# A two-layer transformer on one core: the order of work in the seam behind the first attention

## Chip, cores, metric

The kernel runs on one core of a Trainium2 chip, in one launch. The time is the device time of that launch in microseconds (us). The engines of a core are TensorE (PE), VectorE (DVE), ScalarE (ACT), GpSimd (POOL) and SyncE (SP). Each works through its own list of instructions in order, and they wait for each other by semaphores that are written out by hand.

## What is computed

Two layers over 2 x 1024 tokens of 512 features, all in float32. Each layer adds an attention branch and a feed-forward branch to its input, both fed by the same layer norm. Cut to what matters here:

```python
xn = layernorm(x)                                        # x: (2, 1024, 512)
x = x + attn0(xn) + ffn0(xn)                             # 32 heads of 16, full softmax; base + 8 low-rank experts
xn = layernorm(x)
x = x + attn1(xn) + ffn1(xn)

def attn1(x):                                            # 32 heads of 16, causal
    q, k, v = (heads(x @ W.T + b) for W, b in ...)
    return softmax(mask(q @ k.T / 4)) @ v @ Wo.T + bo

def ffn1(x):                                             # weights looked up from 4-bit and 8-bit codes
    return where(norm(x) > 64, x @ w8.T, x @ w4.T) + bias
```

## The kernel before

The kernel has four large stages, one after the other on TensorE: front(0), attention(0), front(1), attention(1). A front works on four chunks of 512 tokens. For each chunk it turns the normalised rows xn into columns (turn_rows on TensorE, `turned` on ScalarE), then makes eight tiles of queries and keys (ot 0 to 7, each 128 features x 512 tokens), four value tiles (t 0 to 3, each 128 tokens) and four feed-forward tiles y. In front(1) every product is done in split numbers for precision: a weight is kept as a rounded high part (hi) and the rest (lo), and so are the tokens (xnt_hi by ScalarE, xnt_lo by VectorE in turned_rest). One product is then 12 matmuls (parts_product, L1417): hi x hi, hi x lo and lo x hi for four slices of 128. In front(1) a tile y takes two products, one with w4 and one with w8.

The splits of layer 1's weights are GpSimd's work (`split`: a cast, L699, and a subtraction, L701; each adds one to s_split, and TensorE waits for s_split to reach twice the number of splits it needs). The order before: w4 and w8 in step 0 of attention(0), the eight tiles of query and key weights in its last step, and the value weights (wv, all four slices at once) behind the last step, after the last values are weighed. Then a memset (L851) puts ones into the value tile vt, which adds to s_ones, and SyncE's first store of front(1) waits for it.

A tile of queries or keys leaves its bank in two halves: ScalarE (L950, waits until the store of the tile before the last one is done, semaphores qk_out0 and qk_out1), then VectorE (L1245, adds to qk_lo), then SyncE stores it (L545). TensorE may run two tiles ahead. Value tiles go through VectorE (L1275, adds to v_used) and SyncE (L553), tiles y through ScalarE (L973), VectorE (L1296, L1299) and SyncE (L565).

In chunk i of front(1), between ot 2 and ot 3, TensorE also projects the attention's output for chunk i + 1 (project_tile, L1405, four tiles of 128 tokens), and VectorE adds the residual (mix, L1065). For this, VectorE multiplies the context with the reciprocal denominators (`context`, L1056), which GpSimd loads ahead (context_loads L479, reciprocal_loads L489), together with the rows of the residual (row_loads, L500). Then VectorE takes the statistics of the next chunk (L1113, and eight operations on 128 x 4 numbers, L1120 to L1127), ScalarE the square root (`deviation`, L899), and VectorE normalises (L1132, L1137). GpSimd adds the bias sum to a copy of the rows (`residual`, L717, four additions of 128 x 512).

attention(0) runs 16 steps of four heads, each with 16 groups: a half of the queries (512) and a tile of 128 keys. For a group, TensorE makes four score tiles (transposed_scores, L1753), ScalarE their exponentials (L992), and two groups later TensorE weighs the values (weigh_values, L1775). Five banks hold scores at the end, so TensorE can be five score tiles ahead of ScalarE. A finished half of a step is copied to cx by ScalarE (`evacuate`, L882), and GpSimd stores it (context_store, L775 and L778). The last step also projects chunk 0 and prepares it (opening: statistics and normalise; then turn_rows and turned).

Step numbers count from 0, so the last step is 15. The name START is a base value of all semaphores, 2; TT is 4, KT is 4, QKT is 8, P_RING is 3, PV_LAG is 2.

## Time and profile before

| | before |
| --- | --- |
| three runs, us | 1987.0, 1993.04, 1995.57 (median 1993.04) |
| profiled execution, us | 1987.44 |
| its span, first to last instruction, us | 1985.7 |
| TensorE matmuls busy, us | 1908.3 (96%) |
| VectorE busy, us | 1335.9 (67%) |
| ScalarE busy, us | 977.5 (49%) |
| GpSimd busy, us | 464.9 (23%) |
| mean granted clock of TensorE | 0.972 |

In a profile of this kind all times are microseconds from the first instruction, of one profiled execution. Busy times of an engine leave out register, branch and semaphore instructions and the issuing of DMAs from SyncE. The granted clock is that share of TensorE's full 2.4 GHz that it was given; it has two levels, 1.00 and 0.50. A view of waits names the instruction that waited and the one whose end released it. A timeline lists instructions in order of time. "L1753" is line 1753 of the kernel.

### The profile page before, as it was taken

To read this page: it belongs to the slowest core of one execution; us is meant where nothing else is said; L and a number is where in the kernel's file an instruction comes from. 1 tells how busy PE (TensorE), PEld (TensorE's weight loads), DVE (VectorE), ACT (ScalarE), POOL (GpSimd) and SP (SyncE) were. 2 spreads that over 40 slices of the span, in tenths; PEclk is the share of its full clock that TensorE was granted. 3 is DMA by queue.
4 is the path that set the end of the run, shared out by engine and by line. 5 is a ranking of instruction groups with operands and counts; after the bars stand their busy time and mean duration, and the time that the engine had idled before them with its cause. 6 is when DMAs were issued, how large, how long until landed. Compare 5 with 4: busy or idle time off the path is not lost.

```text
span 1985.7 us, 28056 instructions
## 1 busy us (share of the span) xinstructions
PE 1908.3 (96%) x10800; PEld 901.3 (45%) x10800; DVE 1335.9 (67%) x1726; ACT 977.5 (49%) x1913; POOL 464.9 (23%) x707
## 2 busy tenths in 40 slices
PE   6999999999999999999999988999999999999999
PEld 4443434333333333333333347667555555555533
DVE  4674654658899999999998133333447888888822
ACT  1110101106788888887887631111205777777741
POOL 2111111013111121121122530110103344444440
PEclk9999999997999999999999989999998999999989
DMA  6646573443244333345331133534255455567444
GB/s 219 174 140 174 149 190 96 135 111 52 50 75 68 53 53 51 52 73 92 72 74 54 52 98 129 173 104 146 90 125 92 84 90 89 94 102 138 99 117 152
DMA packets 152269, 207.59 MB, mean 105 GB/s; under 512 B 25960, under 2 KB 96584, under 8 KB 150088
## 3 DMA queue, kind: packets, MB, share of 16 engines
q1 hardware_dynamic: 121048, 145.19, 32.8%
q0 software_dynamic: 29600, 60.33, 12.3%
q8 instruction: 85, 1.39, 0.3%
q10 hardware_dynamic: 1488, 0.29, 0.1%
q14 instruction: 48, 0.39, 0.1%
HBM read 131.25 MB, written 73.40 MB: 103 GB/s over the span
## 4 chain that ended last, share of the span: by engine, by line
PE 86%; DVE 6%; DMA 4%; issue 1%; ACT 1%; POOL 1%; ACTq 0%; DVEq 0%; POOLq 0%
PE bank L1775 19%; PE pair L1707 19%; PE pair L1405 15%; PE bank L1753 11%; PE pair L1417 8%; PE bank L1405 6%; DVE mx L1324 4%; PE bank L1417 2%; PE pair L1423 2%; DMA q_parts<-arena 2%; PE pair L1571 1%; PE bank L1432 1%; DMA bqk<-in_bqk 1%; DMA bd4s<-in_bd 1%; DMA res<-arena 1%
## 5 line engine op out<-in xcount | busy, mean ns | idle before, releaser
L1324 DVE TENSOR_REDUCE mx<-pair 128x2 f32<-128x1024 f32 (+2 forms) x840 | 893.6, 1105 | 126.3 <-PE pair L1707 65.9
L992 ACT ACTIVATE arena<-bank 128x512 f32<-128x512 f32 (+1 forms) x1084 | 564.0, 589 | 205.6 <-PE bank L1753 200.0
L992 ACT ACTIVATE prx<-bank 128x512 f32<-128x512 f32 (+1 forms) x539 | 285.0, 587 | 85.9 <-PE bank L1753 84.8
L775 POOL DMA_DIRECT2D ctx<-cx x256 | 125.5, 497 | 553.8 <-ACT cx L882 552.7
L1753 PE MATMUL bank<-qst_first,kst_first 50*128 50x512 f32 (+2 forms) x628 | 234.0, 452 | 5.2 <-ACT prx L992 5.2
L1753 PE MATMUL bank<-qst_third,kst_third 50*128 50x512 f32 (+3 forms) x560 | 202.2, 439 | 2.3 <-ACT arena L992 1.8
L1775 PE MATMUL bank<-arena 128*32 128x512 f32 (+3 forms) x1680 | 203.7, 567 | 0.7 <-ACT cx L882 0.6
L1753 PE MATMUL bank<-qst_second,kst_second 50*128 50x512 f32 (+3 forms) x560 | 202.3, 436 | 0.0
L950 ACT ACTIVATE arena<-pair,bqk 128x512 fp32r<-128x512 f32 x64 | 44.1, 688 | 312.4 <-PE pair L1405 169.9
L1707 PE MATMUL pair<-kst_second,qst_second 48*128 48x512 f32 (+3 forms) x560 | 188.8, 444 | 7.0 <-DVE mx L1324 6.8
L1707 PE MATMUL pair<-kst_third,qst_third 48*128 48x512 f32 (+3 forms) x560 | 179.3, 425 | 3.8 <-DVE mx L1324 3.6
L1707 PE MATMUL pair<-kst_first,qst_first 48*128 48x512 f32 (+3 forms) x560 | 177.2, 420 | 2.9 <-DVE mx L1324 2.7
L1707 PEld LDWEIGHTS pair<-kst_second,qst_second 48*128 48x128 f32 x560 | 90.7, 198 | 130.1 <-DVE mx L1324 120.2
L1707 PEld LDWEIGHTS pair<-kst_third,qst_third 48*128 48x128 f32 x560 | 86.2, 187 | 129.0 <-DVE mx L1324 118.3
L1707 PEld LDWEIGHTS pair<-kst_first,qst_first 48*128 48x128 f32 x560 | 84.7, 185 | 126.5 <-DVE mx L1324 115.0
L1753 PEld LDWEIGHTS bank<-qst_first,kst_first 50*128 50x128 f32 x628 | 107.0, 194 | 58.8 <-ACT arena L992 30.6
L1405 PE MATMUL pair<-arena,wqkv 128*128 128x512 f32 x256 | 126.9, 635 | 0.0
L1753 PEld LDWEIGHTS bank<-qst_third,kst_third 50*128 50x128 f32 x560 | 91.7, 185 | 44.6 <-ACT arena L992 24.9
L1753 PEld LDWEIGHTS bank<-qst_second,kst_second 50*128 50x128 f32 x560 | 92.0, 184 | 33.0 <-ACT arena L992 21.5
L1423 PE MATMUL pair<-upb,halfb 64*128 64x128 bf16 x960 | 104.6, 225 | 0.0
L1405 PE MATMUL pair<-wo,arena 128*128 128x512 f32 x224 | 104.4, 603 | 0.0
L1245 DVE SCALAR_TENSOR_TENSOR arena<-pair,bqk,arena 128x512 fp32r<-128x512 f32 x64 | 47.9, 749 | 82.7 <-ACT arena L950 82.6
(189 smaller groups left out, 2371.4 us busy)
## 6 DMA issues: line engine op xcount, KB each, us to landing
q_parts<-arena SPq DMA_DIRECT2D x32, 512.0 KB, 3.1
k_parts<-arena SPq DMA_DIRECT2D x32, 512.0 KB, 3.1
v_ones<-arena SPq DMA_DIRECT2D x32, 512.0 KB, 3.6
arena<-v_ones SPq DMA_DIRECT2D x22, 512.0 KB, 9.0
qst_first<-q_parts SPq DMA_DIRECT2D x72, 128.0 KB, 4.1
kst_first<-k_parts SPq DMA_DIRECT2D x72, 128.0 KB, 6.6
wo<-code_halves POOLq DMA_DIRECT2D x8, 1024.0 KB, 6.4
prx<-code_halves POOLq DMA_DIRECT2D x8, 1024.0 KB, 5.6
```

Source lines behind the costliest of these rows:

```text
L775: pool.dma_start(ctxd[l][it * QUAD * HD + j * HD:it * QUAD * HD + (j + 1) * HD, cols], cx[32 * j:32 * j + HD, qh]).then_inc(S[f"cx_out{qh} ...
L950: act.activation(qsr[l][:, ot % 2, 0], banks[4 + ot % 2], ACT.Identity, bias=bqk[:, l, ot:ot + 1])\
L992: act.activation(o, banks[ring_use(l, score_place(l, 4 * n + k))[0]][:, off:], ACT.Exp, scale=SCALE)\
L1245: dve.scalar_tensor_tensor(out=qsr[l][:, a, 1], in0=banks[4 + a], scalar=bqk[:, l, ot:ot + 1], in1=qs[l][:, a, 0], op0=ALU.add, op1=ALU.su ...
L1324: ins = dve.reduce_max(mx[:, it % 2, half, 2 * side:2 * side + 2, qt:qt + 1], pair[n % 2][:, :, at:at + w], AX)
L1405: last = pe.matmul(o, a, b, start=start and n == 0, stop=stop and n == len(pairs) - 1)
L1417: last = pe.matmul(o, x, y, start=n == 0, stop=n == len(pairs) - 1)
L1423: last = pe.matmul(o, halfb[r:r + ROWS, a], of[r:r + ROWS, a], start=False, stop=a == 1)
L1432: ins = pe.matmul(o[:, 0:n], qst[l][st][r:r + SROWS, j, qt * P:(qt + 1) * P], kst[l][st][r:r + SROWS, j, k0:k0 + n], start=True, stop=not ...
L1707: ins = pe.matmul(pair[n % 2][:, j, at:at + w], qst[l][st][r:r + SROWS, j, qt * P:(qt + 1) * P], kst[l][st][r:r + SROWS, j, half * CHUNK:h ...
L1753: ins = pe.matmul(banks[ring_use(l, i)[0]][:, at:at + CHUNK - off], kst[l][st][r:r + BROWS, j, kt * P:(kt + 1) * P], qst[l][st][r:r + BROW ...
L1775: ins = pe.matmul(banks[PV_BANK][VW * j:VW * (j + 1), off:], vst[l][it % NSTAGE][:, kt, VW * j:VW * (j + 1)], prs[n % P_RING][:, j, at:at ...
```

## The change

Six moves, all around the end of attention(0) and in the first three chunks of front(1):

- Root: ScalarE's `deviation(1, 0)` goes from behind group 253's exponentials to behind the last ones; the last copies of cx (`evacuate`) go ahead of `turned(1, 0)`. On TensorE the last two weigh_values go ahead of `turn_rows(1, 0)`.
- Residual: GpSimd's `residual(1, 0)` waits until the four row tiles of chunk 0 are normalised (semaphore xn).
- Values' weights: wv is split in the last step, behind the key weights, in four pieces, no more behind the last weigh_values.
- w8: its split leaves step 0 and is done in chunk 0 of front(1), in four pieces, when the eight query and key tiles of chunk 0 have left their banks (qk_lo). TensorE waits for it ahead of the second product of the first tile y.
- Places: w8_hi and wv_hi change places (w8_hi to prx, the third buffer of exponentials; wv_hi to wo[:, 1]).
- Loads: GpSimd's context and reciprocal loads now wait until value tiles have left their banks (v_used): those for chunk 2 behind chunk 0's, those for chunk 3 behind chunk 1's.

The splits' numbers on s_split change with their order.

```diff
--- before.py
+++ after.py
@@ -384,7 +384,7 @@
 
         xnt_hi, xnt_lo = (rounded(n, at, [P, KT, CHUNK]) for n, at in (("xnt_hi", xnt_at), ("xnt_lo", xlo_at)))
         w4_hi, w8_hi, wv_hi = (rounded(n, at, [P, KT, DIM]) for n, at in
-                               (("w4_hi", rbp_at), ("w8_hi", wo_at + 4 * KT * DIM), ("wv_hi", prx_at)))
+                               (("w4_hi", rbp_at), ("w8_hi", prx_at), ("wv_hi", wo_at + 4 * KT * DIM)))
         w4_lo, w8_lo = (rounded(n, at, [P, KT, DIM]) for n, at in (("w4_lo", w4_at), ("w8_lo", w8_at)))
         homes = [spare_at + 4 * CHUNK * n for n in range(KT)] + [wrl_at, lb_at, qwt_at, rb_at]
         wqk_hi = [rounded(f"wqk_hi{ot}", at, [P, KT, P]) for ot, at in enumerate(homes)]
@@ -703,7 +703,7 @@
             def split_qk(ot):
 
                 cols = slice(ot * P, (ot + 1) * P)
-                split(2 + ot, wqk_hi[ot][:, :, :], wqkv[:, :, cols], wqkv_lo[:, :, cols])
+                split(1 + ot, wqk_hi[ot][:, :, :], wqkv[:, :, cols], wqkv_lo[:, :, cols])
 
             def residual(l, i):
 
@@ -727,7 +727,12 @@
 
             def front(l):
                 for i in range(CHUNKS):
+                    if l and i == 1:
+                        pool.wait_ge(F[1]["qk_lo"], START + QKT)
+                        for k in range(KT):
+                            split(1 + QKT + KT + k, w8_hi[:, k], w8[:, k], w8_lo[:, k])
                     if 0 < i < CHUNKS - 1 and l:
+                        pool.wait_ge(F[1]["v_used"], START + TT * i)
                         context_loads(pool, l, i + 1)
                         reciprocal_loads(pool, l, i + 1)
                     if i or l == 0:
@@ -800,8 +805,7 @@
                     context_store(it, 0)
                     if it == 0 and l == 0:
                         pool.wait_ge(D["wt_used"], START + 2 * KT)
-                        for n, (hi, w, lo) in enumerate(((w4_hi, w4, w4_lo), (w8_hi, w8, w8_lo))):
-                            split(n, hi[:, :, :], w[:, :, :], lo[:, :, :])
+                        split(0, w4_hi[:, :, :], w4[:, :, :], w4_lo[:, :, :])
                     if it == last - 1 and l == 0:
 
                         pool.wait_ge(S["pv_done"], START + nb * it)
@@ -833,6 +837,8 @@
                 if l == 0:
                     for ot in range(QKT // 2, QKT):
                         split_qk(ot)
+                    for k in range(KT):
+                        split(1 + QKT + k, wv_hi[:, k], wqkv[:, k, 2 * DIM:], wqkv_lo[:, k, 2 * DIM:])
                 context_store(last, 0)
                 denominators(last - 1, 1)
                 denominators(last, 0)
@@ -840,14 +846,13 @@
                 if l == 0:
                     context_loads(pool, 1, 1)
                     reciprocal_loads(pool, 1, 1)
+                    pool.wait_ge(F[1]["xn"], START + TT)
                     residual(1, 0)
                     row_loads(pool, 1, 1)
                 reciprocal_store(last, 0)
                 context_store(last, 1)
                 if l == 0:
                     pool.wait_ge(S["pv_done"], START + nb * STEPS)
-                    cols = slice(2 * DIM, 3 * DIM)
-                    split(2 + QKT, wv_hi[:, :, :], wqkv[:, :, cols], wqkv_lo[:, :, cols])
                     pool.memset(vt[:, :, :, HD:], 1.0).then_inc(s_ones, 1)
                     pool.wait_ge(S["cx_out1"], 5 * DMA * STEPS)
                     pool.dma_start(dni[:, 1], dense(dend[l], last, 1)).then_inc(S["den1"], DMA)
@@ -1007,12 +1012,12 @@
                     evacuate(n - PV_LAG)
                     exponential(n, 2)
                     exponential(n, 3)
-                    if l == 0 and n == nb * STEPS - 3:
-                        deviation(1, 0)
+                if l == 0:
+                    deviation(1, 0)
+                for n in range(nb * STEPS - PV_LAG, nb * STEPS):
+                    evacuate(n)
                 if l == 0:
                     turned(1, 0)
-                for n in range(nb * STEPS - PV_LAG, nb * STEPS):
-                    evacuate(n)
 
             front(0)
             attention(0)
@@ -1617,7 +1622,7 @@
                         pe.wait_ge(S["qk_lo"], START + (n - 1 if ot >= 2 else QKT * i))
                         if l:
                             if i == 0:
-                                pe.wait_ge(s_split, 2 * (3 + ot))
+                                pe.wait_ge(s_split, 2 * (2 + ot))
                             if ot < 2:
                                 pe.wait_ge(S["xlo"], START + TT * i + (ot + 1 if i else TT - 1 + ot))
                             parts_product(banks[4 + ot % 2], parts(wqk_hi[ot], wqkv_lo[:, :, ot * P:(ot + 1) * P]), every_tok,
@@ -1656,7 +1661,7 @@
                                 pe.wait_ge(A[0]["a_used"], START + len(SIDE_UNITS) // 2)
                         if l:
                             if i == 0 and t == 0:
-                                pe.wait_ge(s_split, 2 * (3 + QKT))
+                                pe.wait_ge(s_split, 2 * (1 + QKT + KT))
                             parts_product(banks[6 + t % 2], parts(wv_hi, wqkv_lo[:, :, 2 * DIM:]), split_tok(t), True, {},
                                           between).then_inc(S["v"], 1)
                         else:
@@ -1680,6 +1685,8 @@
                         else:
                             lo, hi = (6, 7) if t % 2 == 0 else (2, 3)
                             parts_product(banks[lo], parts(w4_hi, w4_lo), split_tok(t), True, {}, between)
+                            if i == 0 and t == 0:
+                                pe.wait_ge(s_split, 2 * (1 + QKT + 2 * KT))
                             parts_product(banks[hi], parts(w8_hi, w8_lo), split_tok(t), True, {}).then_inc(S["y"], 1)
 
                 for i in range(CHUNKS - 1):
@@ -1806,10 +1813,10 @@
                             pe.wait_ge(S["a_used"], START + first + per * (STEPS - 1))
                         if i == 0 or l:
                             project_tile(l + 1, i, t, i == 0)
+                for n in range(total - PV_LAG, total):
+                    weigh_values(n)
                 if l == 0:
                     turn_rows(1, 0)
-                for n in range(total - PV_LAG, total):
-                    weigh_values(n)
 
             pe.wait_ge(s_cst, 2 * DMA)
             front(0)
```

## Rows read from the trace of the kernel before

**Rows 1.** Waits of TensorE, 1130 to 1260 us: who waited for whom, total, times, longest.

```profile
PE bank L1753 <- ACT prx L992: 4.7, 1, 4.7
PE pair L1417 <- DVE arena L1245: 3.2, 1, 3.2
PE bank L1405 <- DVE arena L1065: 2.7, 1, 2.7
```

**Rows 2.** Timeline of ScalarE: start, duration, line, out and in, count, [idle before, releaser].

```profile
1139.88 1.21 ACT L992 ACTIVATE arena<-pair 128x512 f32<-128x512 f32 x2
1140.84 0.75 ACT L992 ACTIVATE arena<-bank 128x512 f32<-128x512 f32 x1
1141.60 1.28 ACT L899 ACT_TABLE_LOAD   x1
1144.73 0.30 ACT L899 ACTIVATE std<-mv,eps_col 128x4 f32<-128x4 f32 x1 [1.85 <-DVE mv L1127]
```

**Rows 3.** Timeline of VectorE, the seam and the end of chunk 0's tiles.

```profile
1139.07 3.88 DVE L1122 TENSOR_TENSOR mv<-stats 128x4 f32<-128x4 f32 x1
...
1145.28 1.91 DVE L1137 TENSOR_SCALAR arena<-arena,mv,rstd 128x512 f32<-128x512 f32 x4
...
1155.17 0.69 DVE L1165 TENSOR_TENSOR xnt_lo<-pair,xnt_hi 128x512 fp32r<-128x512 f32 x1 [1.11 <-ACT xnt_hi L882]
...
1203.54 0.75 DVE L1245 SCALAR_TENSOR_TENSOR arena<-pair,bqk,arena 128x512 fp32r<-128x512 f32 x1 [3.24 <-ACT arena L950]
...
1206.39 0.16 DVE L1120 TENSOR_TENSOR mv<-stats 128x4 f32<-128x4 f32 x1
...
1208.56 0.69 DVE L1275 TENSOR_TENSOR arena<-pair,bv 128x512 f32<-128x512 f32 x1 [1.12 <-PE pair L1417]
```

**Rows 4.** Timeline of GpSimd, from the last step to chunk 0.

```profile
1105.93 0.62 POOL L699 CAST wqk_hi<-wqkv 128x512 fp32r<-128x512 f32 x1
...
1129.85 1.96 POOL L775 DMA_DIRECT2D ctx<-cx  x4 [16.22 <-ACT cx L882]
...
1139.12 5.01 POOL L717 TENSOR_TENSOR arena<-arena,rb 128x512 f32<-128x512 f32 x4
...
1170.80 0.95 POOL L851 MEMSET arena<- 128x1024 f32 x1
...
1185.77 0.78 POOL L479 DMA_DIRECT2D arena<-ctx  x1
```

**Rows 5.** Timeline of TensorE: the transposes and the first product of front(1).

```profile
1150.73 1.97 PE L1531 MATMUL pair<-cst,arena 128*128 128x128 f32 x8
...
1158.81 1.21 PE L1417 MATMUL pair<-xnt_hi,wqk_hi 128*128 128x512 f32 x4
```

**Rows 6.** Windows of 1 us: busy per engine (instructions), granted clock, DMA share, GB/s.

```profile
1145.00:1146.00 1.00, 0.00 (x0) 0.00 (x0) 0.90 (x3) 0.98 (x2) 0.00 (x0) 0.53 1.06 180
...
1200.00:1201.00 1.00, 1.00 (x4) 0.79 (x3) 0.29 (x1) 0.00 (x0) 0.00 (x0) 0.50 0.97 361
```

**Rows 7.** The chain that ended last, merged, 1150 to 1400 us: start, duration, what.

```profile
1184.04 2.79 PE pair L1417 x12
...
1188.36 8.39 DMA q_parts<-arena
...
1215.01 5.87 PE pair L1417 x24
...
1263.10 2.79 PE pair L1417 x12
...
1293.72 5.86 PE pair L1417 x24
...
1328.05 13.73 PE bank L1405 x32
1341.78 25.11 PE pair L1417 x108
...
1367.65 5.86 PE pair L1417 x24
```

## The prediction

> **What bounds the kernel now.** I read the page first: TensorE is busy nearly throughout, so time is won only where it stands still or runs at its lower clock. Second, the waits of TensorE between 1130 and 1260 us, around the seam between the first attention and the second front [rows 1]. The reader should see three stalls there: 4.7 us that end with an exponential on ScalarE, 3.2 us with the low part of a query or key tile on VectorE (L1245), 2.7 us with a residual addition on VectorE (L1065). Third, the timelines tell what stood behind each.
>
> The first stall: ScalarE has finished the exponentials of group 253 (of 0 to 255), loads the square root's table and waits for the variance until 1144.73 [rows 2]. The variance is late because VectorE's 128x4 additions were held: L1122 took 3.88 us where one of the same shape (L1120) takes 0.16 [rows 3], just while GpSimd ran residual(1, 0), 5.01 us from 1139.12 [rows 4]. During the stall the granted clock falls to half (0.53 in the microsecond from 1145) [rows 6], 1.2 of 2.4 GHz.
>
> The second: a query tile's store took 8.39 us (from 1188.36) [rows 7], as GpSimd had issued the context and reciprocal loads of chunk 2 from 1185.77 [rows 4] and both use the same DMA engines. The staging buffer's halves were not free, so ScalarE, VectorE and then TensorE waited, and the clock then read 0.50 at 1200 [rows 6]. The third: SyncE's first store waits for the ones in vt. GpSimd's memset for them ended only at 1171.75 [rows 4], behind the split of the values' weights; so query tile 2 was late, and mix(1, 1) behind it.
>
> **The change part by part.**
>
> Part A, the seam up to the end of query tile 2. The square root moves behind the last eight exponentials, residual(1, 0) behind the normalised rows, and TensorE's last two weigh_values ahead of the transposes. Two exponentials start 0.96 us apart and the next behind them (1139.88, 1140.84) [rows 2], 0.48 each. Eight more from 1141.3 end at 1145.2, and TensorE's scores for them fit between. VectorE's variance now runs while GpSimd stands: eight operations of 0.16 (L1120) [rows 3] in place of some 6 us, ready near 1140 and no longer waited for. Then the table load 1.28 and the square root 0.30 [rows 2] end at 1146.8; after 0.2 for the reciprocal, normalising starts at 1147.05 (1145.28 before, 1.91 us for four tiles [rows 3]). The first row tile comes at 1147.6, so the transposes start there instead of at 1150.73 [rows 5]. What no row shows is the way from there to the first product without the two weigh_values between. From the transposes' start to the end of the third remainder (xnt_lo), which the product needs, it was 5.1 us here (1150.73 to 1155.17 + 0.69 [rows 3, 5]), at half clock: the high end. The low end halves the two pairs of transposes (1.97 us a pair [rows 5]): 3.1. I take 5.1, a row of the same two banks and waits: the product starts at 1152.7 instead of 1158.81 [rows 5]. Note that weigh_values, which covered the remainders before, now runs earlier and covers nothing: TensorE idles some 3 us in pieces between 1146.4 and 1152.7.
>
> Whether the clock falls again for that isn't shown. One spell of low clock cost 1.9 us in chunk 0 (part C). The bounds are none and two of them; I count one, as the pieces add up to about the 3.2 us gap that brought a spell there. Three products of 2.79 us (as the one from 1184.04 [rows 7]) plus 1.9 end at 1163.0; before, 1158.81 + 8.4 = 1167.2. **A = 4.2**, bounds 2.3 (two spells) and 8.1 (way of 3.1, no spell).
>
> Part B, the projection. The values' weights are split in the last step instead, in four pieces of a cast and a subtraction. Four of the same size for the keys ran from 1105.93 until GpSimd fell idle at 1129.85 - 16.22 = 1113.6 [rows 4]: 7.7 us. The new ones lie in that idle 16.22. If that cover were gone, context_store(15, 0) and the denominators behind it on GpSimd would be late by what sticks out, and VectorE's mix with them. Freed of the split, GpSimd goes from normalised rows (1149.0) through the residual (5.0), the row load, the reciprocals' store and five context stores (some 4 us of issuing) and the memset (0.95 [rows 4]) to 1159, instead of 1171.75. The stores of tiles 0 and 1 land near 1163, when ScalarE needs the buffer for tile 2. The row load is issued near 1154.5, some 7 us later than before; even 11 us, as chunk 2's loads took beside stores (1185.77 to the store's end at 1196.75 [rows 4, 7]), land it at 1165.5, and mix takes it up at 1166. So the 2.7 us stall goes, and the four projections take 13.73 us as in chunk 2 (from 1328.05) instead of 16.8 (1167.2 to 1184.04) [rows 7]. **B = 3.1**, bounds 0 (ones as late as before) and 3.1.
>
> Part C, the loads of chunk 2. They now wait for v_used of chunk 0 and so run beside the feed-forward products, whose stores come two products apart. Chunk 0 went from 1184.04 to its first feed-forward product at 1215.01, 30.97 us; chunk 2, which issues no such loads, from 1341.78 to 1367.65, 25.87 [rows 7], with the same products. **C = 5.1**, of it 3.2 stall and 1.9 clock; bounds 0 and 5.1. Chunk 1's projections, which need the loads, start at 1263.10 - 13.7 [rows 7], 34 us after v_used, so 11 us are covered. Behind the new waits on GpSimd stand residual(1, 1) and row_loads(1, 2); these need chunk 0's y tiles anyway, which come after v_used, so nobody waits longer.
>
> Part D, w8's split, moved from step 0 into chunk 0 behind qk_lo 8, again 7.7 us. TensorE wants w8 with the second feed-forward product, 1215.01 + 2.8, while qk_lo 8 came at 1203.54 + 0.75 [rows 3, 7]: 13.5 us, so the new wait on s_split costs nothing unless the split sticks out by 5.8. But L1122 shows what GpSimd's reads do to VectorE [rows 3, 4]. The split falls upon the statistics of chunk 1 (from 1206.39), and the value tiles queue behind them on VectorE. If they get through only at the split's end, 1212.0, value tile 1 is taken up at 1212.2 instead of 1208.56 [rows 3], the product of tile 3, into the same bank, runs from 1212.95 to 1215.75, its addition to 1216.5, and the first feed-forward product starts 1.6 late. At the other end VectorE slips between and loses nothing; the worst is 3.5, with one spell of low clock. I take the held case, as L1122's row does. **D = -1.6**, bounds -3.5 and 0. Step 0 is rid of a split that no one waited for: 0.
>
> The Trainium skill (SBUF — State Buffer, section Who interferes with whom) says that a VectorE instruction with two SBUF inputs and a GpSimd instruction that reads SBUF exclude each other for a whole instruction, while VectorE with at most one SBUF input goes free. L1122's row agrees on who is held, but its 3.88 us span three of GpSimd's four additions, not one. The rule speaks against part D: the statistics read SBUF alone, while step 0's reductions read PSUM. With VectorE held for one instruction at a time, D would be nearer to 0 and the sum up to 1.6 larger.
>
> Part E, the loads of chunk 3, now behind v_used of chunk 1, which went from 1263.10 to 1293.72 [rows 7], 30.62 us against chunk 2's 25.87. **E = 4.75**, bounds 0 and 4.75. The swap of places (w8_hi to prx, wv_hi to wo) costs nothing: prx is free once the values are weighed, wo[:, 1] since the look-ups.
>
> **Sum**: 4.2 + 3.1 + 5.1 - 1.6 + 4.75 = 15.55 us. The profiled execution took 1987.44 (span 1985.7) and would take 1971.9. The median of the three runs stands 5.6 above it, at 1993.04; with the gain taken from that: **1977.5**.
>
> **The rivals.**
>
> 1. The store stalls stay: it is not the loads that delay the stores, or something else collides with them. C and E go: 4.2 + 3.1 - 1.6 = 5.7, time 1987.3. For it: my yardstick, chunk 2, is one chunk. Against: it issues a reload behind each store and still has no stall.
>
> 2. The seam gains nothing: square root, normalising, transposes and remainders stand in line behind the last exponential, with no TensorE work left to cover them. A = 0, sum 11.35, time 1981.7. For it: 5.65 us pass from 1147.05 to the product even in my sum. Against: the 4.7 us stall and much of the low clock disappear.
>
> 3. It doesn't do what it says: GpSimd's queue, held by residual(1, 0) until the rows are normalised, sets the ones no earlier. B = 0, sum 12.45, time 1980.6. Against: 12 us of lead.
>
> 4. Slower: the clock, fallen at the thinned seam, stays at half. Place: from query tile 0 of chunk 0 to its first feed-forward product, 8.4 + 13.7 + 25.9 = 48 us of work at full clock. Each microsecond of it costs another one at half; the sign turns when over 15.55 + 1.9 = 17.45 us of it run low. All 48 would give 1977.5 + 48 - 1.9 = 2023.6. For it: the clock fell at the seam before [rows 6]. Against: it was full again by 1184.04, where a product takes 2.79 [rows 7], and the products come without gaps.
>
> **How the numbers follow.** A measurement of this kernel can tell some 0.5%, 10 us, from no change. My forecast has 0.62, rival 1 has 0.14, rival 2 0.10, rival 3 0.06, rival 4 0.04, and 0.04 goes to two losses at once, with under 10 us left. Faster: 0.62 + 0.10 + 0.06 = 0.78; same: 0.14 + 0.04 = 0.18; slower: 0.04. The low end takes the best bounds, 8.1 + 3.1 + 5.1 + 4.75 = 21.05, from the profiled execution's 1987.44: 1966. The high end takes in rival 1: 1988.
>
> **What would show it.** ScalarE loads one table at the seam, not two; no wait of L1753 for an exponential; the first product some 6 us after TensorE's last weigh_values; the memset of ones well ahead of the projections; no query or key store over 5 us; 25.9 us from projections to feed-forward in chunk 1, some 27.5 in chunk 0. I would be wrong if stores still took 8 us, if w8's wait showed among TensorE's, or if the clock read 0.50 through the projections.

## The result and the profile after

The changed kernel takes **1977.86 us** (median of 20 runs, 1970.37 to 1992.56); the kernel before takes 1988.64 in the same comparison (20 runs, 1979.51 to 2001.22). The ratio is 0.9952, with an interval from 0.9936 to 0.9968: a gain of 9.5 us (6.4 to 12.7). The forecast time was 1977.5, yet the forecast gain was 15.55, and that lies outside the interval. Time and gain disagree because the kernel before runs 4.4 us faster here than the three runs to which the forecast's gain was applied. At 0.48% the gain stands at the bound between "faster" and "same" of the prediction.

| | before | after |
| --- | --- | --- |
| median of 20 runs, us | 1988.64 | 1977.86 |
| profiled execution, us | 1987.44 | 1977.64 |
| its span, us | 1985.7 | 1975.7 |
| TensorE matmuls busy, us | 1908.3 | 1906.2 |
| mean granted clock | 0.972 | 0.974 |

Lines of the changed kernel are five higher than before around the seam (L1250 is the old L1245, L997 the old L992). Its waits of TensorE from 1130 to 1260 us answer to [rows 1]:

```profile
PE pair L1422 <- DVE xnt_lo L1170: 2.3, 2, 1.4
PE pair L1536 <- DVE arena L1142: 1.3, 1, 1.3
PE pair L1536 <- DVE xnt_lo L1170: 1.1, 1, 1.1
PE pair L1422 <- DVE arena L1280: 1.0, 1, 1.0
PE bank L1782 <- ACT arena L997: 0.3, 1, 0.3
```

All three stalls of [rows 1] (4.7, 3.2, 2.7) are gone. What came in their place at the seam is 1.3 for the normalised rows, 1.1 and 0.9 for the remainders. The chain that ended last, merged, answers to [rows 7]:

```profile
1159.29 8.54 PE pair L1422 x36
1167.83 13.73 PE bank L1410 x32
1181.56 16.76 PE pair L1422 x72
...
1202.87 0.69 DVE arena L1280
1203.57 3.27 DMA v_ones<-arena
1206.93 0.70 DVE arena L1280
1207.68 5.81 PE pair L1422 x24
...
1241.81 13.73 PE bank L1410 x32
1255.54 25.16 PE pair L1422 x108
1280.72 0.70 DVE arena L1280
1281.46 5.81 PE pair L1422 x24
```

Three products (36 matmuls) take 8.54, so the clock is full from the first one on; the projections take 13.73; from the first product to the end of chunk 1 no query store stands in the chain any more. The memset of ones ends at 1166.48, ahead of the projections:

```profile
1165.50 0.98 POOL L856 MEMSET arena<- 128x1024 f32 x1
```

To set the parts against each other I cut the kernel at ScalarE's instructions: the copies of cx (L882 before, L887 after) and the first query tile of each chunk (L950, L955). Before, the last step's first copy stands at 1128.93 and the first copy of attention(1) at 1511.87; after, at 1135.89 and 1503.42 (starts in the timelines):

| stage, us | before | after | gain | forecast |
| --- | --- | --- | --- | --- |
| copy of cx to chunk 0's first query tile | 33.0 | 26.5 | 6.5 | A 4.2 |
| chunk 0 | 82.0 | 74.0 | 8.0 | B + C + D 6.6 |
| chunk 1 | 78.7 | 73.8 | 4.9 | E 4.75 |
| chunk 2 | 76.6 | 78.7 | -2.1 | 0 |
| chunk 3 to the first copy of attention(1) | 112.7 | 114.6 | -1.9 | 0 |
| sum | 382.9 | 367.5 | 15.4 | 15.55 |

So the parts won 19.4 us and 4.0 were given back at chunks 2 and 3, where nothing is changed. Ahead of the seam the profiled execution after is 7.0 us longer (all of it by the second copy of cx, at the end of step 0: 514.7 against 507.4), behind the stretch 1.5 shorter; to rounding, that leaves the 10.0 us between the spans.

### The profile page after: what moved, and what is told of

Its sections match the earlier page's. It is cut to its first block, busy times and chain, and to the rows that moved or that the text cites. A ratio compares the mean times of both kernels' runs of the same rounds, so it can differ in the third digit from the quotient of the medians.

```text
span 1975.7 us, 28066 instructions
## 1 busy us (share of the span) xinstructions
PE 1906.2 (96%) x10800; PEld 902.3 (46%) x10800; DVE 1333.1 (67%) x1726; ACT 973.8 (49%) x1911; POOL 465.4 (24%) x719
## 4 chain that ended last, share of the span: by engine, by line
PE 87%; DVE 6%; DMA 4%; ACT 1%; issue 1%; ACTq 0%; SPq 0%; POOL 0%; DVEq 0%; POOLq 0%
PE pair L1714 19%; PE bank L1782 19%; PE pair L1410 15%; PE bank L1760 10%; PE pair L1422 9%; PE bank L1410 7%; DVE mx L1329 4%; PE bank L1422 2%; PE pair L1428 2%; PE pair L1576 1%; PE bank L1437 1%; DMA bqk<-in_bqk 1%; DMA bd4s<-in_bd 1%; DMA res<-arena 1%; DMA q_parts<-arena 1%
## 5 line engine op out<-in xcount | busy, mean ns | idle before, releaser
L997 ACT ACTIVATE arena<-bank 128x512 f32<-128x512 f32 (+1 forms) x1084 | 563.8, 590 | 205.9 <-PE bank L1760 201.1
L997 ACT ACTIVATE prx<-bank 128x512 f32<-128x512 f32 (+1 forms) x539 | 285.1, 587 | 85.1 <-PE bank L1760 84.1
L955 ACT ACTIVATE arena<-pair,bqk 128x512 fp32r<-128x512 f32 x64 | 44.0, 688 | 307.6 <-PE pair L1410 172.0
L1760 PEld LDWEIGHTS bank<-qst_first,kst_first 50*128 50x128 f32 x628 | 106.7, 193 | 53.1 <-ACT arena L997 30.2
L1782 PE MATMUL bank<-prx,arena 128*32 128x512 f32 (+1 forms) x784 | 101.9, 592 | 0.0
```

The source lines that it names most:

```text
L955: act.activation(qsr[l][:, ot % 2, 0], banks[4 + ot % 2], ACT.Identity, bias=bqk[:, l, ot:ot + 1])\
L997: act.activation(o, banks[ring_use(l, score_place(l, 4 * n + k))[0]][:, off:], ACT.Exp, scale=SCALE)\
L1760: ins = pe.matmul(banks[ring_use(l, i)[0]][:, at:at + CHUNK - off], kst[l][st][r:r + BROWS, j, kt * P:(kt + 1) * P], qst[l][st][r:r + BROW ...
L1782: ins = pe.matmul(banks[PV_BANK][VW * j:VW * (j + 1), off:], vst[l][it % NSTAGE][:, kt, VW * j:VW * (j + 1)], prs[n % P_RING][:, j, at:at ...
```

## The experiments

A stage below is one of the table's. Ratios are against the kernel before on the same chip.

**x1, x11, x12: the changed kernel again, unedited; x5: the kernel before again.** How far do totals and stages repeat?

> The changed kernel once more, without an edit. Its trace shows 18.9 us won between the last step of the first attention and chunk 2 (6.3 at the seam up to the end of query tile 2, 3.1 in the projections, 4.9 in chunk 0, 4.7 in chunk 1), but the spans differ by 10.0 only: the other stages are 9 us longer than in the trace of before (4.7 us up to the first copy of cx, 2.6 in step 0, 4.1 in chunks 2 and 3, less 2.5 at the end). Theory V (these stages vary from one execution to the next with the spells of low clock, and the change has no part in them): this trace shows the four gains again within 2 us, while the other stages lie elsewhere, in sum within about 6 us of the trace of before on either side; the ratio to before comes out near 0.991 to 0.995. Theory S (the change makes step 0 and chunks 2 and 3 longer): step 0's second half is 29.8 us again, not 27.2, and chunk 2 up to chunk 3 is 78.7 again, not 76.6.

> The changed kernel once more, unedited, for one more trace and more timings beside the last version. Theory V: 26.5 us of the seam's measure (28 with a spell of low clock), 74.0 in chunk 0, 73.8 in chunk 1 again; ratio 0.991 to 0.996.

> The changed kernel once more, for a fourth trace. What is open: in its three traces so far, chunks 2 and 3 of the first front, where no instruction is changed, take 117.1 to 117.3 and 55.7 to 55.8 us, with a spell of low clock of 13.7 us near 325 us; in both traces of before they take 113 to 114.4 and 53.9, with a spell of 6.8. Theory P (it goes with the built program): 117 and 55.7 again, with the spell of 13.7. Theory C (it goes by chance with each execution, as six other kernels with most of the change showed 114 to 115 and 53.9): about even chances of either, so 53.9 would settle for C and 55.7 would leave it open. At the seam both expect 26.5 us for the measure (28 to 29 with a spell), 74.0 in chunk 0, 73.8 in chunk 1.

> The kernel before once more, without an edit, for a second trace of it. Theory V (outside the seam and chunks 0 to 2 the length of a stage goes with the spells of low clock in that execution): the three stalls of 4.7, 2.7 and 3 us at the seam and in chunks 0 and 1 are there again, from the copy of cx of step 15's first half to the first query tile of front(1) it is 33 us again (26.5 in the changed kernel), chunk 0 is 82 and chunk 1 78.7 again; the other stages lie elsewhere by some us, step 0's second half between 24 and 30 us. Theory S: step 0 is 27.2 again and chunk 2 76.6 again, below all traces with the changed order.

| | ratio, time | to the second copy of cx | seam | chunk 0, 1 | chunk 2, 3 | seam to attention(1) |
| --- | --- | --- | --- | --- | --- | --- |
| before | | 507.4 | 33.0 | 82.0, 78.7 | 76.6, 112.7 | 382.9 |
| x5 (before) | 1987.47 | 507.1 | 33.0 | 82.0, 78.6 | 76.6, 112.7 | 383.0 |
| after | 0.9952 [0.9936, 0.9968], 1977.86 | 514.7 | 26.5 | 74.0, 73.8 | 78.7, 114.6 | 367.5 |
| x1 | 0.9924 [0.9895, 0.9954], 1975.34 | 511.2 | 26.4 | 74.0, 73.8 | 78.5, 114.8 | 367.5 |
| x11 | 0.9953 [0.9930, 0.9976], 1983.01 | 516.6 | 26.5 | 74.0, 73.8 | 78.8, 114.4 | 367.4 |
| x12 | 1978.72 | 509.3 | 27.9 | 74.0, 73.8 | 79.2, 117.5 | 372.5 |

Chunks 0 and 1 repeat to 0.1 us, and so does the seam but for x12's 27.9; the changed stages are known far better than the totals. What moves is where the clock is at half.

The expectations get divided answers. Step 0's second half takes 29.8 us in after and x11, 26.4 in x1 and 27.2 in x12, before and x5: that goes by the execution. So does the spell near 325 us: x12 has one of 6.8, and 114.4 in chunk 2 of the first front, theory C's figures. But chunk 2 of the second front takes 78.5 to 79.2 in all four traces of the changed kernel and 76.6 in both of the kernel before, which x1's text set as the sign of theory S; x3 and x7, with most of the change, have 76.5.

The windows view at the start of chunk 3 (columns as in [rows 6]), first of the kernel before:

```profile
1394.00:1409.00 15.00, 14.14 (x62) 8.44 (x61) 7.03 (x13) 4.26 (x11) 3.82 (x4) 1.00 0.20 77
```

The same of after:

```profile
1383.00:1391.00 8.00, 8.00 (x25) 4.81 (x24) 1.32 (x4) 0.69 (x1) 2.21 (x2) 0.57 0.00 0
```

And of x12:

```profile
1379.00:1397.00 18.00, 18.00 (x48) 10.32 (x48) 3.92 (x9) 3.43 (x8) 2.45 (x3) 0.53 0.08 30
```

A mean of 0.57 over 8 us is 6.9 us at half clock, by this estimate 3.4 us of work lost; x12's 0.53 over 18 us is 17, some 8.5 lost. TensorE's idle times just ahead are the same, 1.4 and 0.9, in all 14 traces; in after's view of waits, 1370 to 1390:

```profile
PE pair L1422 <- DVE xnt_lo L1170: 1.4, 1, 1.4
PE bank L1437 <- DVE xnt_lo L1170: 0.9, 1, 0.9
```

x1, x11, x4 and x6 have a spell like after's, and x8, x9 and x10 one like x12's. Neither trace of the kernel before has one, nor x2, x3 and x7. x3 and x7 hold between them every instruction of the change, so no single one of these brings the spell by itself. But it is in nine of eleven traces with most of the change and in none of three without, so whether the change makes it likelier stays open.

Each run's mean granted clock is on record too. It is 0.971 on average over the 20 runs of the changed kernel; in x1's comparison it is 0.972 against 0.970 for the kernel before, in x11's 0.970 against 0.972. To some 0.001, which is 2 us, the kernel as a whole has no less low clock after the change. The span times this clock is an estimate of the span at full clock throughout, as if TensorE set the time everywhere. It varies far less than the span: in x11's twelve runs from 1918.3 to 1925.3, where the spans go from 1971.9 to 1987.8. Its mean falls by 11.6 us in x1 (1931.5 to 1919.9) and by 11.2 in x11 (1933.2 to 1922.0).

Up to the second copy of cx, in code that the change hardly touches (w8's split leaves step 0), all 14 traces lie between 497.7 and 516.6. A single span therefore can't show a gain of 10 us.

**x2: the loads alone.** The kernel before with part C and E's wait and nothing else.

```diff
                     if 0 < i < CHUNKS - 1 and l:
+                        pool.wait_ge(F[1]["v_used"], START + TT * i)
                         context_loads(pool, l, i + 1)
```

> The kernel before with one part of the change alone: GpSimd's context and reciprocal loads for chunks 2 and 3 wait for the value tiles (v_used). If these loads are what holds up the stores of queries and keys (the prediction's parts C and E), the stalls of 3.2 and 3.0 us at L1245 are gone, the way from the projections' end to the first feed-forward product is 25.9 us in chunks 0 and 1 instead of 31.0 and 30.6, and the gain is about 9.8 us, ratio 0.995. If the stores collide with something else (rival 1), a store of 8 us and both stalls remain, ratio 1.000.

Ratio 0.994 [0.9907, 0.9973], 1979.32 us. Chunk 0 takes 76.9 (82.0 before), chunk 1 73.9 (78.7): 5.1 and 4.75. The waits of TensorE keep the seam's two stalls and lose the stores':

```profile
PE bank L1754 <- ACT prx L993: 4.6, 1, 4.6
PE bank L1406 <- DVE arena L1066: 2.7, 1, 2.7
```

This one line gives 9.9 us of stages. Chunk 0 has 2.9 left to win from the rest of the change, which is B + D.

**x3: the change without that wait.** The line above is taken out of the changed kernel.

> The changed kernel without the two waits for v_used ahead of the context and reciprocal loads. In chunk 0 the loads then stand behind w8's split, so they start near the end of the value tiles anyway; in chunk 1 they start at the projections' end as before. My reading (loads and stores share the DMA engines): chunk 0 keeps its 26 us, chunk 1 goes back to about 30.6 with one stall of 3 us at L1250 or its neighbour, 4.7 us lost, ratio about 0.997 to 0.998. If the loads do no harm (rival 1), chunk 1 stays at 25.9 and the ratio is that of the changed kernel, about 0.995.

Ratio 0.9912 [0.9882, 0.9941], 1974.89. Chunk 1 is back at 78.8, and TensorE's wait in it is back:

```profile
PE pair L1421 <- DVE arena L1249: 3.3, 1, 3.3
```

The chain shows the store behind that wait:

```profile
1244.84 8.50 DMA q_parts<-arena
```

GpSimd issues the loads of chunk 3 just ahead of that store:

```profile
1240.83 0.77 POOL L479 DMA_DIRECT2D arena<-ctx  x1 [17.00 <-PE bank L1409]
```

This shows E's cause. C's isn't tested by it: chunk 0 takes 74.2, as GpSimd stays behind w8's split, which itself waits for qk_lo, so the loads of chunk 2 still come late; C's cause rests on x2. The whole run is no slower than the changed kernel's, although a 5-us stall is back: totals with intervals of some 6 us to each side don't tell this, the stages do. Its six runs also had the higher clock, 0.976 on average against x1's 0.972.

**x4: the residual not held back.**

```diff
                     reciprocal_loads(pool, 1, 1)
-                    pool.wait_ge(F[1]["xn"], START + TT)
                     residual(1, 0)
```

> The changed kernel without GpSimd's wait for the normalised rows ahead of residual(1, 0). The prediction held this wait for needed, since GpSimd's additions held VectorE's variance by some 5 us before. Theory H (the wait is needed): the square root comes later than the last exponential's end plus 1.3 us, and the first product of front(1) is later by up to 1 us or more. Theory C (the eight exponentials that now run ahead of the square root cover the held variance, which ends near 6 us after the additions start): square root and first product stand as in the changed kernel within 0.3 us, and the memset of ones comes about 8 us earlier, so that the store of the first query tile goes out when that tile is ready and query tile 2 on ScalarE no longer waits 1.9 us for it. TensorE does not wait for that, so the time is the changed kernel's, within the 0.3% that can be told.

Ratio 0.9912 [0.9882, 0.9941], 1975.06. The seam takes 26.4, as in x1, chunk 0 74.0. VectorE's addition is held as in [rows 3], beside the same four additions of GpSimd:

```profile
1141.26 3.88 DVE L1126 TENSOR_TENSOR mv<-stats 128x4 f32<-128x4 f32 x1
```

With the root behind the last exponentials that no longer matters for the time of the seam, which is theory C. Its memset was to come about 8 us earlier and comes 2.2 earlier (its end 28.4 us behind the last step's first copy of cx, 30.6 in after), as GpSimd then waits for the normalised rows at the row load; query tile 2 doesn't wait for its buffer any more.

**x6: the root back in its old place**, the other moves kept: `deviation(1, 0)` behind group 253, `turned` and `turn_rows` ahead of the last copies and weigh_values.

```diff
+                    if l == 0 and n == nb * STEPS - 3:
+                        deviation(1, 0)
                 if l == 0:
-                    deviation(1, 0)
+                    turned(1, 0)
...
-                for n in range(total - PV_LAG, total):
-                    weigh_values(n)
                 if l == 0:
                     turn_rows(1, 0)
+                for n in range(total - PV_LAG, total):
+                    weigh_values(n)
```

> The changed kernel with the root back where it was: the square root behind group 253's exponentials, the transposes ahead of TensorE's last two weigh_values, the copies of cx behind the turned columns. GpSimd's wait for the normalised rows stays. The measure is the time from the copy of cx of step 15's first half to the first query tile of front(1) on ScalarE: 33.0 us before, 26.5 changed. Theory R (the root's move won it): the wait for an exponential at L1760's place is back with nearly 5 us and the measure is above 30. Theory W (holding GpSimd's residual back won it): the variance is ready when group 253 is through, so the square root costs two table loads and 0.3 us, some 2.9 us, and TensorE waits about 2.8 us for an exponential; but the last two weigh_values cover the remainders again, and the measure is 26 to 28, 1.7 more if a spell of low clock falls on it.

Ratio 0.9926 [0.9898, 0.9954], 1974.73. The seam takes 30.2, between 33.0 and 26.5. ScalarE's timeline shows what the old place costs with the variance ready:

```profile
1139.65 1.28 ACT L904 ACT_TABLE_LOAD   x1
1140.94 0.30 ACT L904 ACTIVATE std<-mv,eps_col 128x4 f32<-128x4 f32 x1
1141.26 1.28 ACT L997 ACT_TABLE_LOAD   x1
1142.55 0.60 ACT L997 ACTIVATE prx<-bank 128x512 f32<-128x512 f32 x1
```

Two table loads and the root take 2.9 us, and TensorE waits for the exponential behind them:

```profile
PE bank L1760 <- ACT prx L997: 2.8, 1, 2.8
```

A low clock follows (mean 0.57 from 1142 to 1154, some 10 us at half). So the wait is theory W's, while the measure is theory R's, for the low clock was longer than the 1.7 us that W allowed for it. The other moves, the residual's among them, took 2.8 us off the seam, and the root's the rest: 3.8 against after, 2.3 against x12, where low clock falls on the seam too.

**x7: w8's split earlier.** The four pieces go to attention(0)'s end, behind the last reciprocal_store; the block of four with its wait leaves chunk 0.

```diff
                     reciprocal_store(last, 1)
+                    for k in range(KT):
+                        split(1 + QKT + KT + k, w8_hi[:, k], w8[:, k], w8_lo[:, k])
```

> The changed kernel with w8's split not behind the query and key tiles of chunk 0 (qk_lo) but right behind GpSimd's last reciprocal store, some 14 us earlier, where VectorE only reads PSUM beside one SBUF tile. If GpSimd's reads are what holds the statistics: the eight 128x4 operations (L1125 to L1132 in the changed kernel) take 1.0 us again instead of 2.8, and the way from the projections' end to the first feed-forward product of chunk 0 goes from 26.1 to 25.9 us. If they are held by something else, they stay at 2.8. The time doesn't change by more than 0.3 us, which no timing shows.

Ratio 0.9923 [0.9897, 0.9949], 1973.57. Chunk 0 takes 73.8 instead of 74.0: **D is -0.2**. The reason stands in VectorE's timeline. With the split alongside (after), the statistics of chunk 1 run

```profile
1198.95 0.15 DVE L1125 TENSOR_TENSOR mv<-stats 128x4 f32<-128x4 f32 x1
1199.02 0.62 DVE L1126 TENSOR_TENSOR mv<-stats 128x4 f32<-128x4 f32 x1
1199.57 0.15 DVE L1127 TENSOR_TENSOR mv<-stats 128x4 f32<-128x4 f32 x1
1199.76 1.26 DVE L1128 TENSOR_SCALAR mv<-mv 128x4 f32<-128x4 f32 x1
1200.93 0.15 DVE L1129 TENSOR_TENSOR mv<-mv 128x4 f32<-128x4 f32 x1
1201.12 0.47 DVE L1130 TENSOR_SCALAR mv<-mv 128x4 f32<-128x4 f32 x1
1201.50 0.15 DVE L1131 TENSOR_SCALAR mv<-mv 128x4 f32<-128x4 f32 x1
1201.69 1.26 DVE L1132 TENSOR_TENSOR mv<-mv 128x4 f32<-128x4 f32 x1
```

and GpSimd beside them

```profile
1199.02 0.60 POOL L699 CAST w_hi<-w 128x512 fp32r<-128x512 f32 x1
1199.70 1.29 POOL L701 TENSOR_TENSOR w_lo<-w,w_hi 128x512 fp32r<-128x512 f32 x1
1200.94 0.62 POOL L699 CAST w_hi<-w 128x512 fp32r<-128x512 f32 x1
1201.64 1.29 POOL L701 TENSOR_TENSOR w_lo<-w,w_hi 128x512 fp32r<-128x512 f32 x1
```

Each held operation waits for about one cast or one subtraction, then VectorE gets through. The eight take some 4 us (1.0 in x7), more than the 2.8 of the expectation. Value tile 1 is taken up at 1202.87, and of the delay only 0.2 us reaches TensorE: 26.12 from the projections' end to the first feed-forward product in after, 25.92 in x7.

**x9: the same split in one piece.** `split(1 + QKT + KT, w8_hi[:, :, :], w8[:, :, :], w8_lo[:, :, :])` in place of the four, and TensorE's number on s_split to match.

> The changed kernel with w8's split in one piece of 2048 elements a partition, at the same place (behind qk_lo of chunk 0). In four pieces VectorE's eight statistics took 3.9 us instead of 1.0, and the ones that waited took 0.47 to 0.62 and 1.26 us, about one cast or one subtraction of GpSimd. In one piece a cast took 1.89 and a subtraction 4.55 us in the kernel before. Theory O (VectorE is held for one GpSimd instruction at a time): one of the statistics now takes about 4.5 us, the eight end some 5.5 us after they begin, value tile 1 is taken up 1.6 us later than in four pieces, TensorE waits for it, and the way from the projections' end to the first feed-forward product of chunk 0 is 27 to 28 us instead of 26.1. Theory T (VectorE loses in proportion to GpSimd's whole work, which is 1.3 us shorter in one piece): the eight take less than 3.9 us and the way stays at 26.1 or less.

1986.92 us (one run). VectorE's timeline:

```profile
1202.26 4.62 DVE L1126 TENSOR_TENSOR mv<-stats 128x4 f32<-128x4 f32 x1
```

GpSimd's beside it:

```profile
1202.23 4.62 POOL L701 TENSOR_TENSOR w_lo<-w,w_hi 128x2048 fp32r<-128x2048 f32 x1
```

One addition of 128x4 is held for all of one subtraction, as theory O has it. The way from the projections' end to the first feed-forward product is 27.64 (1184.72 to 1212.36) against 26.12 after (1181.56 to 1207.68), and chunk 0 takes 75.5: 1.5 us, about the 1.6 that the prediction set for a VectorE held to the split's end.

**x8: the values' weights split behind the last weigh_values again**, in four pieces.

```diff
-                    for k in range(KT):
-                        split(1 + QKT + k, wv_hi[:, k], wqkv[:, k, 2 * DIM:], wqkv_lo[:, k, 2 * DIM:])
                 context_store(last, 0)
...
                     pool.wait_ge(S["pv_done"], START + nb * STEPS)
+                    for k in range(KT):
+                        split(1 + QKT + k, wv_hi[:, k], wqkv[:, k, 2 * DIM:], wqkv_lo[:, k, 2 * DIM:])
```

> The changed kernel with the values' split back behind the last weigh_values, ahead of the memset of ones, in its four pieces (part B undone). The memset then ends about 7.7 us later, near 9 us behind the first query tile's low part; SyncE's first store follows at once and lands 3 us later, and ScalarE's query tile 2, VectorE's mix and TensorE's third projection wait for it. My working (prediction's part B with A's gain in place): TensorE waits some 5 to 6 us at L1410 in the projections of chunk 0, and the projections take 19 us instead of 13.7; the ratio rises by 0.003. If the ones are not what mattered (rival 3), the projections stay at 13.7.

Ratio 0.9929 [0.9902, 0.9957], 1979.91. Chunk 0 takes 81.6 instead of 74.0. TensorE's waits have a new row:

```profile
PE bank L1410 <- DVE arena L1070: 4.4, 1, 4.4
```

GpSimd's timeline shows the split, and the memset behind it:

```profile
1161.10 0.63 POOL L699 CAST wv_hi<-wqkv 128x512 fp32r<-128x512 f32 x1
1161.81 3.23 POOL L701 TENSOR_TENSOR wqkv_lo<-wqkv,wv_hi 128x512 fp32r<-128x512 f32 x1
...
1170.69 0.96 POOL L856 MEMSET arena<- 128x1024 f32 x1
```

The ones come 40.2 us behind the last step's first copy of cx, in after 30.6, and query tile 2 and the mix behind it are late: 4.4 us of stall, and some 3.4 of a low clock that followed (from 1176 to 1183). The projections take some 21 us, where 19 were expected. So the old place costs more with the new seam (7.6) than the 3.1 it cost before. Counted from the first query tile on ScalarE, the ones come 11.6 us later, in the kernel before 9.8, and the low clock adds to that. One subtraction took 3.23 instead of 1.27 while VectorE multiplied the context (L1061, 2.40 from 1161.48): GpSimd is held here, so the blocking goes both ways.

**x10: a further version.** w8 as in x7; chunk 0's root on VectorE by four steps of Heron's method (three operations of some 0.2 us each, no table on ScalarE); transposes 0 and 1 ahead of the last two weigh_values, 2 and 3 behind, and `turned` likewise.

```diff
+                    for _ in range(4):
+                        then(dve.reciprocal(rstd[:, :], root))
+                        then(dve.scalar_tensor_tensor(out=q, in0=v, scalar=2.0, in1=rstd[:, :], op0=ALU.mult, op1=ALU.mult))
+                        then(dve.scalar_tensor_tensor(out=root, in0=root, scalar=0.5, in1=q, op0=ALU.mult, op1=ALU.add))
...
+                if l == 0:
+                    turn_rows(1, 0, (0, 1))
                 for n in range(total - PV_LAG, total):
                     weigh_values(n)
                 if l == 0:
-                    turn_rows(1, 0)
+                    turn_rows(1, 0, (2, 3))
```

> A version that goes on from the runs: the changed kernel with w8's split right behind the last reciprocal store, and with chunk 0's square root on VectorE (four steps of s = (s + v / s) / 2 on the 128x4 numbers, some 3 us), so that no square root table is loaded at the seam; the transposes of tiles 0 and 1 go ahead of TensorE's last two weigh_values, those of tiles 2 and 3 behind them. Theory: the rows are normalised before the last exponential ends, the remainders' wait is covered by weigh_values, and the measure from the copy of cx of step 15's first half to the first query tile on ScalarE is 23 to 24 us instead of 26.5 (without a spell of low clock), chunk 0's way 25.9. Rival: VectorE's chain of some 16 dependent operations takes longer than the exponentials and the measure stays at 26 or more. In time it is 3 us at most, ratio lower by 0.0015, within what can be told.

**Ratio 0.9872 [0.9844, 0.9899], 1966.51 us**, against 0.9953 [0.9930, 0.9976] for the changed kernel on the same chip (x11): the intervals don't meet. The seam takes 23.4, 3.1 less than after, chunk 0 73.8. TensorE now fills most of the way to the first product:

```profile
1143.22 1.09 PE L1546 MATMUL pair<-cst,arena 128*128 128x128 f32 x8
1144.24 1.06 PE L1792 MATMUL bank<-prx,arena 128*32 128x512 f32 x8
1145.12 1.04 PE L1792 MATMUL bank<-arena 128*32 128x512 f32 x8
1146.10 1.09 PE L1546 MATMUL pair<-cst,arena 128*128 128x128 f32 x8
1148.26 1.17 PE L1432 MATMUL pair<-xnt_hi,wqk_hi 128*128 128x512 f32 x4 [1.07 <-DVE xnt_lo L1180]
```

These two stages account for 3.3 us of the 16.5 by which the medians differ. In the profiled execution even these are given back, by 17 us of half clock at chunk 3 (the stretch to attention(1) takes 367.7). The rest of the 16.5 goes with the clock: its mean is 0.976 over these six runs and 0.970 over x11's twelve, and the span times the clock differs by 3.1 (1918.9 against 1922.0). Whether the edit raises the clock or chance does isn't shown.

## Why the prediction was right or wrong

- **What bounds the kernel:** right. The three stalls of [rows 1] were real and went.
- **A, forecast 4.2, measured 6.5: the mechanism right, the size too small.** The events came nearly where forecast. All of the profile after stands 6.96 us later at the last step's copy of cx; with that taken off, the first product starts at 1159.29 - 6.96 = 1152.33, against 1152.7. The way from the transposes is 4.4 us (1154.92 to 1159.29), between the bounds. The step that missed is "I count one": the spell of low clock (1.9) isn't there in after, x1, x4 and x11. It is there in x12 (the seam 27.9), and in x3, x7, x8 and x9 (28.0 to 29.0), which leave the seam's order as it is. So A is 6.5 without a spell and 4.0 to 5.1 with one, and the same program shows both. Rival 2 is out.
- **B, 3.1: right**; the projections take 13.73, and the memset ends at 1166.48 - 6.96 = 1159.52, against 1159. That is 1.4 us ahead of the projections, less than the "well ahead" of the forecast, but enough. x8 shows the cause, and a price above 3.1 if the split went back.
- **C, 5.1: right.** x2 alone gives 5.1. Rival 1 is out: x2 (chunks 0 and 1) and x3 (chunk 1) show that the loads delayed the stores.
- **D, forecast -1.6, measured -0.2: too large.** The step that failed is "I take the held case, as L1122's row does": VectorE isn't held to the split's end but for one GpSimd instruction at a time. x9, with one long instruction in place of eight, has the forecast's loss, 1.5. The rows of x9 (4.62 beside 4.62), of after (0.62 and 1.26 beside 0.60 and 1.29) and of x8 (GpSimd held, 3.23) show this. The Trainium skill (SBUF — State Buffer, section Who interferes with whom) lets a VectorE instruction with one SBUF input go free only outside its two-port modes, a condition that the prediction leaves out, and says of these modes that whoever issues first gets the shared ports for its whole instruction and the other is blocked for that time. In this trace one input was no safeguard: TENSOR_SCALAR, which reads one tile, was held for 1.26 and 0.47 (L1128, L1130); whether it ran in such a mode no run shows. The 3.88 of L1122, which x4 shows again, spans three of four additions of 1.25, not one instruction, and why stays open. The forecast named the smaller loss and didn't take it.
- **E, 4.75: right** (4.9 by the stages, 4.7 by the chain: 1255.54 to 1281.46 is 25.92, before 30.62). x3 shows the cause.
- **The sum, 15.55 against 9.5 [6.4, 12.7]: too large.** In after's profile the parts gave 19.4, more than forecast. The step that failed is the sum's silent one, that the rest of the kernel stands still: from chunk 2 on 4.0 us went back in after, 4.0 and 3.9 in x1 and x11 and 7.4 in x12, most of it low clock at the start of chunk 3. The net of the stretch is 15.4, 15.4, 15.5 and 10.5. The runs without a trace show it by their clocks: C counted 1.9 us of low clock as won, and the seam lost most of its own, yet the mean clock of the whole kernel stays at 0.971. What is left, by span times clock, is 11.6 and 11.2 us of work and waits. So low clock that left the changed stages came back elsewhere; why stays open.
- **Rival 4**, a clock that stays low: out for the place named; in after the clock was full from the first product through the projections. The kind of loss it named came some 220 us later, and smaller.
- **Rival 3** is out: the residual's wait delays the ones by 2.2 us only, and TensorE's projections take 13.73 with it and without it (x4).

That the time came within 0.4 us of the forecast is luck: the kernel before was 4.4 us faster in the comparison than in the three runs, and the gain, 10.8 by the medians, 4.8 smaller than the sum.

## What to carry over

Put a group of loads behind the burst of stores that it would delay, where its data has slack: one wait gave 10 of the 19 us. When GpSimd must work beside VectorE, cut its work into short instructions; in the splits the small operations then lost one of them each, and slack absorbed that. Four short additions in a row still held one operation for 3.88 us (x4). Price a change by stages cut at named instructions and repeat the unedited kernel: here chunks 0 and 1 repeat to 0.1 us, while whole runs spread by 20. Where a run's mean clock is on record, look at the span times the clock before crediting a difference to the edit.

## What the runs showed of the hardware

- With the same gaps ahead (1.4 and 0.9 us), the clock at the start of chunk 3 was low for none, 7 or 17 us. One can't conclude from a gap in one trace that the clock will fall for it in the next.
- A table load cost 1.28 us in all, and the root began 0.01 us behind it (x6: 1139.65 to 1140.94). The Trainium skill (ScalarE: Activation LUTs, section What ACT_TABLE_LOAD costs) adds a drain of some 1.38 us to each switch; no such gap stands beside these loads, and the measured 1.28 decides.
- A small addition on VectorE took from 0.15 to 4.62 us for the same 512 numbers, by what GpSimd ran beside it.
